# The fp16 high half of the feed-forward's hidden layer: copied by VectorE from one fp32 gelu, where ScalarE computed the gelu twice

**Trace summary.** The page is one execution under the profiler, slowest core; times in us unless marked ns, Lnnn a source line. Parts: engine busy times, 40 slices in busy tenths (PEclk is TensorE's granted clock), DMA queues, the critical chain, the costliest instruction groups (busy, mean ns, idle before and its releaser), DMA issues.

```text
span 1819.0 us, 47408 instructions
## 1 busy us (share of the span) xinstructions
PE 1747.2 (96%) x18873; PEld 1010.1 (56%) x18873; DVE 1108.8 (61%) x3191; ACT 926.3 (51%) x1681; POOL 726.3 (40%) x992
## 2 busy tenths in 40 slices
PE   6779999999999999999999999999999999999989
PEld 3555655656455565655656465565655556465544
DVE  6775765747656574765747566574765757466550
ACT  4546455454554546455454555545455454545532
POOL 3244344434343433434444433443434344434422
PEclk9789999999999999999999999999999999999989
DMA  5210101001010100101001010100101001010000
GB/s 179 70 40 11 39 20 35 24 12 34 16 39 20 35 13 13 39 20 35 24 11 35 16 39 20 35 17 13 35 20 39 20 12 34 16 39 19 15 14 18
DMA packets 70797, 54.05 MB, mean 30 GB/s; under 512 B 47418, under 2 KB 70548, under 8 KB 70548
## 3 DMA queue, kind: packets, MB, share of 16 engines
q1 hardware_dynamic: 70548, 50.60, 9.9%
HBM read 25.01 MB, written 12.58 MB: 21 GB/s over the span
## 4 chain that ended last, share of the span: by engine, by line
PE 83%; DVE 11%; issue 3%; POOL 2%; ACT 0%; DMA 0%; DVEq 0%; POOLq 0%; SPq 0%; ACTq 0%
PE psum L1288 48%; PE psum L1354 15%; PE psum L1600 4%; PE psum L1467 2%; PE psum L1494 2%; PE psum L1589 2%; POOL x L573 2%; PE psum L1370 2%; PE psum L1642 1%; PE psum L1478 1%; DVE x L1029 1%; DVE space_u L1018 1%; DVE bn L918 1%; PE psum L1633 1%; PE psum L1615 1%
## 5 line engine op out<-in xcount | busy, mean ns | idle before, releaser
L519 POOL TENSOR_TENSOR hT_lo<-space_g,hT_hi 128x512 f16<-128x512 f32 x192 | 221.9, 1156 | 359.9 <-ACT hT_hi L654 359.9
L1288 PE MATMUL psum<-space_n,w_hi 128*128 128x512 f16 x1152 | 345.1, 381 | 1.9 <-DVE space_n L945 1.6
L511 POOL TENSOR_TENSOR rstd<-ve,minus_half 128x1 f32<-128x1 f32 (+1 forms) x192 | 116.4, 606 | 364.0 <-DVE neg_mean L927 362.0
L1354 PE MATMUL psum<-w_hi,hT_hi 128*128 128x384 f16 x768 | 251.2, 327 | 0.0
L1354 PE MATMUL psum<-w_hi,hT_lo 128*128 128x384 f16 x768 | 250.3, 326 | 0.0
L1354 PE MATMUL psum<-w_lo,hT_hi 128*128 128x384 f16 x768 | 250.3, 326 | 0.0
L653 ACT ACTIVATE space_g<-psum,vecs 128x512 f32<-128x512 f32 x192 | 131.9, 687 | 172.1 <-PE psum L1288 171.5
L1288 PE MATMUL psum<-space_n,w_lo 128*128 128x512 f16 x576 | 219.1, 380 | 0.0
L1288 PEld LDWEIGHTS psum<-space_n,w_hi 128*128 128x128 f16 x1152 | 107.3, 98 | 129.0 <-issue 6.8
L1018 DVE TENSOR_TENSOR space_u<-psum,space_u 128x768 f16<-128x768 f32 x64 | 60.8, 949 | 155.8 <-ACT space_u L719 155.8
L1009 DVE TENSOR_TENSOR space_p<-psum,mask 128x768 f32<-128x768 f32 x64 | 61.2, 957 | 126.9 <-PE psum L1467 126.9
(11 more groups left out here) (257 smaller groups left out, 3980.6 us busy)
## 6 DMA issues: line engine op xcount, KB each, us to landing
vB<-space_v SPq DMA_DIRECT2D x256, 49.5 KB, 2.0
xin<-x_dram SPq DMA_DIRECT2D x16, 768.0 KB, 4.8
out_dram<-resid SPq DMA_DIRECT2D x64, 192.0 KB, 1.9
hT_hi<-L_ffn_W_dram SPq DMA_DIRECT2D x4, 576.0 KB, 4.1
adj_in<-adj_dram SPq DMA_DIRECT2D x16, 128.0 KB, 4.6
hT_lo<-L_ffn_W_dram SPq DMA_DIRECT2D x3, 576.0 KB, 3.9
hT_hi<-L_gnn_Wv_dram SPq DMA_DIRECT2D x1, 576.0 KB, 5.6
hT_hi<-L_gnn_Wk_dram SPq DMA_DIRECT2D x1, 576.0 KB, 6.6
```

Of the source, the lines that this page charges most:

```text
L511: steps.done(pl.tensor_tensor(rstd[:, t, :], ve[:, t, :], minus_half[:, 0:n], ALU.pow))
L519: pl.tensor_tensor(hT[1][:, m, :], gel[m % 2][:, :], hT[0][:, m, :], ALU.subtract)\
L1288: last = pe.matmul(o, lhs(k, a), rhs(k, b), start=(n == 0), stop=(n == total_ - 1))
L1354: last = pe.matmul(bank(6 + t % 2, width=D), hT[a][:, m, t * P:(t + 1) * P], w_2[b][:, m, :], start=(n == 0), stop=(n == 3 * HC - 1))
```

**Timings so far.**

| | before |
|---|---|
| measured, median of 3 | 1820.34 us |
| profiled execution, its own time | 1821.0 us |
| its span | 1819.0 us, 47408 instructions |
| TensorE matmuls | 1747.2 us busy, 96% |
| VectorE | 1108.8 us, 61% |
| ScalarE | 926.3 us, 51% |
| GpSimd | 726.3 us, 40% |
| gelu to fp32 (L653) | x192, 687 ns each |
| gelu to fp16 (L654) | x192, 679 ns each |
| low half (L519) | x192, 1156 ns each |
| chain that ended last, by engine | PE 83%, DVE 11%, issue 3%, POOL 2%, ACT 0% |

**Task.**

```python
x = x + gnn(layernorm(x), adj)            # 12 heads, scores masked by adj, softmax, values
# second block, on layernorm(x):
normed = _ln(hidden_states, g1, b1)
...                                        # the 10 chosen nodes of a graph get attention, the others a pooled mix
h = hidden_states + merged
n2 = _ln(h, g2, b2)
ffn = jax.nn.gelu(n2 @ W1 + bf1, approximate=False) @ W2 + bf2      # 384 -> 1536 -> 384
return h + ffn
```

**Patch.** The second gelu is dropped. ScalarE's gelu to fp32 signals a new semaphore, `f1_gel`; VectorE waits for it, copies `gel` to fp16 as `hT[0]` and signals `f1_hi`, on which GpSimd's subtraction waits as before. TensorE, which reuses the PSUM bank, now waits for `f1_gel`. VectorE's copies stand in its program two before each masked shift and four after the last; those of the last group come at the end.

```diff
             def feed_hi(f, m):
                 act.wait_ge(s["f1_ps"], count(f, HC, m + 1))
                 if m >= 2:
                     act.wait_ge(s["f1_lo"], count(f, HC, m - 1))
-                act.activation(gel[m % 2], bank(6 + m % 2), ACT.Gelu, bias=bf1[:, m:m + 1])
-                act.activation(hT[0][:, m, :], bank(6 + m % 2), ACT.Gelu, bias=bf1[:, m:m + 1])\
-                   .then_inc(s["f1_hi"], 1)
+                act.activation(gel[m % 2], bank(6 + m % 2), ACT.Gelu, bias=bf1[:, m:m + 1])\
+                   .then_inc(s["f1_gel"], 1)
...
+            def feed_round(f, m):
+
+                dve.wait_ge(s["f1_gel"], count(f, HC, m + 1))
+                dve.tensor_copy(hT[0][:, m, :], gel[m % 2]).then_inc(s["f1_hi"], 1)
...
+                def rounded(*blocks):
+                    if feed:
+                        for m in blocks:
+                            feed_round(f, m)
+
+                rounded(0, 1)
                 shift(0)
+                rounded(2, 3)
                 shift(1)
+                rounded(4, 5)
                 shift(2)
+                rounded(6, 7)
                 shift(3)
+                rounded(8, 9, 10, 11)
                 turned(0)
...
             for_groups(dve, first_steps, both)
+            for m in range(HC):
+                feed_round(groups - 1, m)
             for t in range(TILES):
                 summed(groups - 1, t)
...
             def feed1(f, m):
                 if m >= 2:
-                    pe.wait_ge(s["f1_hi"], count(f, HC, m - 1))
+                    pe.wait_ge(s["f1_gel"], count(f, HC, m - 1))
...
             def feed2(f, t, part):
                     if t < 2:
-                        pe.wait_ge(s["f1_hi"], count(f, HC, HC - 1 + t))
+                        pe.wait_ge(s["f1_gel"], count(f, HC, HC - 1 + t))
```

More of the change, by code:

```diff
@@ L281, in gnn_ffn_kernel @@
             mix_ps sc_ps mix_read h_ready stats3 norm3 n2_ready t3_ps n2T_hi n2T_lo resid_set
-            f1_ps f1_hi f1_lo f2_ps o_ready out_done0 out_done1 out_done2 out_done3 dve_step pool_step x1b_set""".split()
+            f1_ps f1_gel f1_hi f1_lo f2_ps o_ready out_done0 out_done1 out_done2 out_done3 dve_step pool_step x1b_set""".split()
         s = {n: sem(n) for n in names}
```

**Predicted.** The prediction took TensorE to bound the kernel where the change acts, with nothing reaching its path: 1820.3 + 0 = 1820 us. It gave 8 times in 10 between 1816.5 and 1823.5 us, and 0.85 for within 0.2%.

**Outcome.** The kernel needs nearly the same time, 0.18% less.

The changed kernel took 1818.34 us (median of 20 runs, 1816.43 to 1819.78); the kernel before, on the same chip, 1821.22 us (20 runs, 1819.96 to 1825.48). The ratio is 0.9982, 95% interval 0.9976 to 0.9989: 2.9 us less, by the interval 2.0 to 4.4 us (1821.22 x 0.0011 and x 0.0024).

What follows compares the result with a forecast made beforehand.

Steps and rivals of the forecast that it cites:

- TensorE bounds the stretch, and a product never waits for a gelu: Last scores to first down-projections: TensorE's pieces follow without a hole, 1036.39 to 1044.97 us; no gelu wait on that chain.
- VectorE's copies delay its masked shifts but never TensorE: After the last shift: copies of at most 0.73 us delay it about 0.65 us, leaving 0.36 us before block 10's gelu.
- The way to a slower kernel, copies and subtractions twice as long side by side: Block 8's low half ready at 1045.24, its successor's gelu 0.96 us late for TensorE, 1834.7 us; slower had chance 0.06.
- ScalarE's earlier start on the exponentials gains nothing, because TensorE is busy with the down-projections for longer than that: After the up-projections: TensorE's down-projections from 1044.97 us outlast the time ScalarE gains before the exponentials, so gain 0.

**Why the prediction was right, and where a step of it was wrong.**

The forecast was 1820 us, no change within 0.2%, and the kernel took 1818.34 us against 1821.22: 0.18% less, inside the range of 1816.5 to 1823.5 us, with an interval of 0.11 to 0.24% that lies clear of zero and reaches over the 0.2%. The sum had put the gain at 0; it was 2.9 us. The range held because the step that was wrong was worth little here, not because every step was right.

**TensorE bounds the stretch, and a product never waits for a gelu: right.** The pieces of TensorE's chain from the last scores through the last four up-projections to the first down-projections kept their lengths, 0.70, 7.88 and 3.90 us, before and after.

**VectorE's copies delay its masked shifts but never TensorE: right, with the sizes too large.** The copy was estimated at 0.73 us from a copy of 384 columns that took 0.545; it took 0.427 us at the median. The estimate's model was a copy that reads a broadcast column. The Trainium skill (VectorE: DVE Perf Modes, "Mode 2×_2P — use both read ports for one tensor") states that a copy with source and destination in SBUF can move two elements a cycle, fp32 too; the trace fits, for 512 columns took 0.427 us here and 384 of the broadcast source 0.545, but no run tells the modes of the two copies apart. The last shift came 0.36 us late, not 0.65, and the low half of block 8 (of 0 to 11) was ready 1.04 us ahead of the gelu that reuses its buffer (1042.35 - 1041.31), where 0.36 had been forecast.

**The way to a slower kernel, copies and subtractions twice as long side by side: it didn't come.** GpSimd's subtraction took 1.157 us at the median, 1.156 before. The two did run side by side: 61 of the 192 copies overlapped a subtraction, and took 0.45 us at the median where the others took 0.43; the subtractions beside them took 1.157 us, the others 1.158.

**"ScalarE's earlier start on the exponentials gains nothing, because TensorE is busy with the down-projections for longer than that": wrong, and this is the main cause of the gain.** It is true of the first exponential alone: that one ended at 1048.42 us, and TensorE came out of the down-projections at 1048.80. The step set the time gained against the length of the down-projections, and did not place the table load and the two exponentials inside it. TensorE transposes the probabilities of tile 0 and then at once those of tile 1, and the second exponential ended at 1049.16 us, when TensorE was at the last transposes of tile 0; those of tile 1 started 0.14 us later, where 0.06 is the usual step. The 24 transposes took 1.02 us, and with the exponentials 0.58 us earlier 0.89 to 0.90. That is 0.13 us in each of the 15 groups that have a feed-forward beside their attention, 2.0 us of the 2.9.

The runs show that it is this one activation and no other. With the last block of the twelve, block 11, alone given to VectorE, the transposes took 0.90 us and the kernel 2.2 us less than before (ratio 0.9992, 0.9983 to 1.0001, so here the transposes' rows decide and not the time); with all the others given to it and block 11 left on ScalarE, they took 1.03 us and the kernel gained nothing (ratio 1.000, 0.9991 to 1.0009). With one gelu more of ScalarE at block 11, the kernel took 8.5 us longer (ratio 1.0042, 1.0025 to 1.0059), nearly the whole 0.59 us in each of 15 groups: ScalarE's line from the last product through gelus, a table load of 1.28 us and two exponentials had been at the edge of TensorE's path. So of the 192 activations removed, the 15 ahead of the exponentials paid, and the rest gained nothing that the runs can show.

The profile hid the wait. The transposes' row shows 0.0 us idle, because a transpose's recorded time, 0.22 us, is longer than the step from one to the next, and covers a hole of 0.08 us. The Trainium skill (Perfetto Trace Analysis, "Summary: the profiler window per engine type") states that TensorE's records run to an estimated end; the trace fits, for records of 0.22 us follow each other in pairs 0.06 us apart. The number that tells is the group's busy time at an equal count, 36.8 us before and 34.9 after: 1.9 us.

What stays open is the other 0.9 us of the 2.9. The interval of the gain, 2.0 to 4.4 us, nearly allows that there is none. In the profiles the time of the first scores (39.93 to 42.84 us after the start in seven profiles) moves by 0.8 to 1.0 us between two runs of one kernel, and the late starts at the loop's back edge by up to 0.7 us. Another part of the profiles' difference lies in the last group's up-projection, which TensorE began after 8.6 us in which it was busy for only 1.8. The granted clock was 0.50 (1.2 GHz) for its first 4.7 us before the change and its first 3.8 us after, and there its matmuls started 0.43 us apart instead of 0.22, 11 times before and 9 times after: 0.4 us less. In the seven profiles the kernels whose transposes waited had 11 to 14 such steps and those without the wait 8 to 10, but no run tells whether the change moved them.

**What to carry to other kernels.**

In this kernel, work taken off an engine paid only where that engine's next result was the one awaited. In another, look for the last instruction ahead of it and count the slack to the instruction that uses it, not to the stage. Where a consumer takes several results in a row, check each of them, for the first may be early and the second late. And check a wait on TensorE by the steps between starts, or by a group's busy time at equal count, since holes shorter than a record's length count as busy.

**What the runs showed of the hardware.**

**The loop's back edge can cost TensorE a hole.** In the profile of before, 8 of the 13 passes through the loop have one ahead of the first matmul of a new pass. TensorE's timeline in one of them:

```profile
367.05 0.38 PE L1288 MATMUL psum<-space_t_hi,w_qk_lo 128*128 128x512 f16 x1
367.54 0.39 PE L1288 MATMUL psum<-space_n,w_hi 128*128 128x512 f16 x1
```

By their unrounded starts these two are 0.48 us apart, where 0.22 is the step without a hole. In all eight a 16384-byte packet of the instruction queue had ended 1.50 to 1.68 us before the late matmul; in the five passes without a hole it had ended earlier, 1.38 us or more before the last matmul of the old pass, against 1.02 to 1.31. In the other profiles the border is less sharp: there is a hole with the packet 1.41 us ahead of that last matmul, and none with one 1.30 us ahead. That fits code that arrives late, but no run here moved it. The Trainium skill (Runtime: NRT & Kernel Launch, "Instruction fetch mechanics") states that a taken branch to code outside the window must wait for a fetch, in blocks of 16 KiB; the packet's size of 16384 bytes agrees; that a fetch makes the hole is not shown.

**Two activations in a row start closer than they last.** The fp16 gelu of 128x512 started 0.58 us after the fp32 gelu, which is recorded with 0.69 us. So the activation that was dropped gave back 0.58 us, and the run with one more of them cost 0.59 us per group.
